# A transformer kernel on one core: second attention tile projected and loaded in another place, maxima subtracted ahead of the transposes

## The chip, the cores and the metric

The kernel runs on one core of one Trainium2 chip. The metric is the device time of one execution in microseconds (us). Before the change three runs gave 993.20, 993.87 and 994.36 us, so the median is 993.87 us. Less is better.

## What is computed

The reference takes 64 images of 3 x 128 x 128 in float32. Each is cut into 64 patches (tokens) of width 192. Then follow, one after the other:

```python
x = layernorm(patches @ patch_w + patch_b) + positions
identity = x
x = gelu(x @ ff1_w + ff1_b) @ ff2_w + ff2_b              # feed-forward, width 768
x = attention(x) + identity                              # 12 heads of 16, 64 tokens
x = gelu(x @ ff1_w + ff1_b) @ ff2_w + ff2_b + x          # the same weights again
h = layernorm(x + attention2(x))                         # 12 heads, the tokens of an image
h = layernorm(h + experts(h))                            # 3 experts, one chosen per image
```

An attention is `softmax(q k^T / 4) v` for each head and image, with a projection before and one behind it.

## The kernel before, in words

All work is split into 8 tiles of 512 tokens (`NT = 8`, `TILE = 512`). The stages run one after the other on all engines: `patch_stage`, `ff_stage` (named ff1 in the program), `att_stage` (at1), `ff_stage` (ff2), `att_stage` (at2), a routing stage, and the experts. The trace's names leave the number out: `ff_` stands for both feed-forwards and `at_` for both attentions, and at1 lies at about 213 to 430 us, at2 at about 569 to 800 us. Tensors between stages go through device memory (y, x2, x3), feature-major, 768 KB a tile.

Products that must be as exact as float32 are made of a high and a low part: `product_fm` (L83) and `product_tm` (L94) issue five matmuls each. ScalarE (ACT) writes the rounded high part of a result, VectorE (DVE) the rest.

**The order of the work is written out by hand.** Each engine has a function per stage, with waits on semaphores, and executes strictly in that order. SyncE (SP) issues most loads from one queue; ScalarE and GpSimd (POOL) issue some.

*Feed-forward.* For tile t and each of six blocks f of 128 hidden columns, TensorE (PE) makes the hidden block (five matmuls), then the second product of the block three places earlier (`LAG = 3`; five matmuls, and in ff2 three more for the residual in the last block). So three second products of the last tile are left over: at `t == NT` the function `body` makes them back to back (the "drain"). ScalarE's `finish` and VectorE's `finish` then write the last output tile, and GpSimd stores it. SP loads tile t into one of two buffers when the second products of tile t-2 are done (`load`, L470).

*Attention, one tile.* A tile has three projections (j = 0, 1, 2, giving keys and queries; `pe_project`, `act_project` L1055, `dve_project` L1171) into a small buffer `at_ks`. From there, DMAs place the pieces into the block-diagonal operands: `place_k` issues 8 transfers of 32 KB (L867) and `place_q` 2 of 128 KB (L874). A tile takes 16 key transfers for j = 0, two `place_q` for j = 1, and 8 key transfers and one `place_q` for j = 2, all issued by SP, in that order. For the first tile GpSimd issues those of j = 2. Attention then goes in four slots a tile (n = 0 to 31), one for 128 tokens. Slot n on TensorE, in this order:

1. `scores(n)`, nine matmuls (L1318 to L1320); they overwrite the only score buffer and so wait for the exponential of slot n-1;
2. transposes of slot n-3's output (L1350, L1351);
3. a projection of a later tile (slots j = 0, 1, 3) or values of the next tile (j = 2); none is left in the last tile;
4. twelve transposes of the exponentials of slot n-1 (L1366), which wait for their low part from GpSimd (`at_el`, L1015);
5. `less_max(n)`: two matmuls (L1327) that subtract each row's maximum, which VectorE has found from the scores (L1208, 12 maxima a row), and free ScalarE's exponential (L1117);
6. values of the second half of the tile (j = 0), then the product of weights and values of slot n-2 (L1386), then the output projection.

*The joint between feed-forward and attention.* The feed-forward is handed `following.first`, pieces of the next attention's first tile, and puts them into its own last tile: the three projections of attention tile 0 before f = 0, 1, 2 (`first_tensor`, `first_scalar`, `first_vector`), and on SP `first_sync`, called behind the load of the last feed-forward tile: small tensors, attention tile 0 into `at_res` (L919), the placements of tile 0 except GpSimd's, and attention tile 1 into `at_x` (L933). The first projection of attention tile 1, `(1, 1, 0)`, comes at the start of the attention stage, behind the first values. There SP first issues the residual of tile 0 (L968, 768 KB), waits for VectorE's part of that projection (`made`), and places tile 1: 16 key transfers, the residual of tile 1, 4 of queries, 8 of keys, 2 of queries. In ff2, SP also streams the experts' weights through `load_piece` and `store_piece`, whose buffers lie where the attention's small tensors go; `pieces_stored` waits for the last of those stores. In ff1 the corresponding wait is for zeros written to the operands (`zeroed`).

## Time and profile before

| what | value |
|---|---|
| median of 3 runs | 993.87 us (993.20 to 994.36) |
| the profiled execution | 1000.72 us, span 999.0 us |
| TensorE busy, instructions | 873.5 us (87%), 7066 matmuls |
| weight loads | 758.4 us (76%) |
| VectorE / ScalarE / GpSimd busy | 691.6 / 556.7 / 351.9 us (69 / 56 / 35%) |
| mean granted TensorE clock | 0.943 |
| chain that ended last | PE 45%, issue 16%, DVE 11%, DMA 8%, ACT 7%, POOL 5%, SPq 4% |

The durations come from the profiled execution, whose span is 1.7 us shorter than its own time (1000.72 us); it was 0.7% slower than the median. A busy TensorE is a modelled figure, as matmuls overlap: the start of the next one is what counts. A wait is printed in brackets before the instruction that ended it, with the releaser. A granted clock of 1.0 is TensorE's 2.4 GHz, 0.5 is 1.2 GHz.

### The profile page before, as it was taken

Reading aid. Unit: us, or ns where it says so; the run is one execution under the profiler, and the core shown is the slowest. Engines: PE = TensorE matmul, PEld = TensorE weight load, DVE = VectorE, ACT = ScalarE, POOL = GpSimd, SP = SyncE. Lnnn points to the kernel's source line nnn. Section 1 sums busy time; section 2 is a strip of 40 time slices with the busy share of each in tenths; the row PEclk is TensorE's granted clock in tenths of the full one; section 3 lists DMA queues with packets and bytes.
Section 4 is the critical chain, followed back from the end, with each engine's and each line's share of the span. In section 5 each row is a group of like instructions: output and inputs, shape, how many; then the busy total and the mean of one; then the engine's idle time right before and its main releaser. Section 6 shows DMA issues by size and latency. Waiting matters only on the chain.

```text
span 999.0 us, 21823 instructions
## 1 busy us (share of the span) xinstructions
PE 873.5 (87%) x7066; PEld 758.4 (76%) x7066; DVE 691.6 (69%) x1624; ACT 556.7 (56%) x932; POOL 351.9 (35%) x379
## 2 busy tenths in 40 slices
PE   6997999986999999789999968999999728999991
PEld 6986888775887878667777758999998627898891
DVE  5999665754666666645787545888888634888885
ACT  4533443554888888733444565777777217556540
POOL 0111100044455555502231253666666400233331
PEclk9998999998999999969899998999999758999996
DMA  7584785465355655625766654455552036667651
GB/s 294 189 291 161 268 338 188 140 192 129 92 138 161 159 157 152 221 73 187 254 235 237 169 155 108 113 138 146 143 135 65 21 98 250 204 248 254 198 184 36
DMA packets 114475, 172.86 MB, mean 173 GB/s; under 512 B 61984, under 2 KB 72544, under 8 KB 109536
## 3 DMA queue, kind: packets, MB, share of 16 engines
q1 hardware_dynamic: 92896, 119.94, 38.6%
q0 software_dynamic: 10944, 32.52, 9.3%
q10 hardware_dynamic: 10560, 19.47, 6.4%
q8 instruction: 39, 0.64, 0.3%
q14 instruction: 36, 0.29, 0.1%
HBM read 94.21 MB, written 40.85 MB: 135 GB/s over the span
## 4 chain that ended last, share of the span: by engine, by line
PE 45%; issue 16%; DVE 11%; DMA 8%; ACT 7%; POOL 5%; SPq 4%; POOLq 2%; DVEq 0%; ACTq 0%
PE at_po L1386 4%; DMA at_x<-y 3%; PE at_pt L1366 3%; SPq L867 3%; DVE pe_xl L262 2%; PE ff_hid L86 2%; POOL at_el L1015 2%; POOL out L1621 2%; PE ff_hid L87 2%; PE ff_acc L665 2%; PE ff_hid L88 2%; PE at_sc L1327 2%; PE ff_hid L90 2%; PE ff_hid L89 2%; PE ff_acc L666 2%
## 5 line engine op out<-in xcount | busy, mean ns | idle before, releaser
L1015 POOL TENSOR_TENSOR at_el<-at_ee,at_eh 128x768 f16<-128x768 f32 x64 | 105.5, 1649 | 151.6 <-ACT at_vt L1085 89.3
L588 ACT ACTIVATE ff_g<-ff_hid,ff_bias 128x512 f32<-128x512 f32 x96 | 65.9, 689 | 105.3 <-PE ff_hid L90 102.8
L1208 DVE TENSOR_REDUCE at_mx<-at_sc 128x12 fp32r<-128x768 f32 x64 | 61.2, 957 | 45.9 <-PE at_sc L1320 44.4
L637 DVE CAST ff_gh<-ff_g 128x512 fp32r<-128x512 f32 x96 | 47.0, 490 | 65.0 <-ACT ff_g L588 63.2
L1386 PE MATMUL at_po<-all_vb,at_et 128*128 128x68 bf16 x1920 | 71.9, 195 | 11.0 <-DVE at_ot L1216 7.6
L639 DVE TENSOR_TENSOR ff_gl<-ff_g,ff_gh 128x512 fp32r<-128x512 f32 x96 | 79.2, 825 | 3.3
L1386 PEld LDWEIGHTS at_po<-all_vb,at_et 128*128 128x128 f16 x1920 | 64.8, 98 | 20.8 <-issue 17.3
L1318 PE MATMUL at_sc<-all_kb,all_q 128*128 128x256 f32 x192 | 59.8, 311 | 18.6 <-DMA all_kb<-at_ks 13.4
L1117 ACT ACTIVATE at_ee<-at_sc 128x768 f32<-128x768 f32 x64 | 51.9, 810 | 42.0 <-PE at_sc L1327 41.6
L1713 ACT ACTIVATE mo_g<-mo_hid,mo_w 128x512 f32<-128x512 f32 x60 | 41.1, 685 | 60.7 <-PE mo_hid L90 43.6
L996 POOL TENSOR_TENSOR all_vb<-at_vt,at_one 64x576 bf16<-64x576 bf16 x64 | 73.0, 1141 | 3.7 <-ACT at_vt L1085 1.2
L1831 PE MATMUL mo_acc<-mo_w,mo_gh 128*128 128x384 f32 x240 | 70.0, 362 | 0.0
L329 PE MATMUL pe_emb<-pe_wh,pe_xh 128*128 128x192 f32 x192 | 55.2, 287 | 11.1 <-DVE pe_xl L262 10.6
L1832 PE MATMUL mo_acc<-mo_w,mo_gl 128*128 128x192 f32 x240 | 60.5, 252 | 0.0
L1320 PE MATMUL at_sc<-all_kb,all_q 128*128 128x256 f32 x192 | 54.9, 286 | 0.0
L1319 PE MATMUL at_sc<-all_kb,all_q 128*128 128x256 f32 x192 | 54.9, 286 | 0.0
L1120 ACT CAST at_eh<-at_ee 128x768 f16<-128x768 f32 x64 | 53.3, 833 | 2.0
L330 PE MATMUL pe_emb<-pe_wl,pe_xh 128*128 128x192 f32 x192 | 53.9, 281 | 0.0
L331 PE MATMUL pe_emb<-pe_wh,pe_xl 128*128 128x192 f32 x192 | 53.8, 280 | 0.0
L1110 ACT ACTIVATE at_ot<-at_po,at_cols 128x128 fp32r<-128x128 f32 x64 | 23.4, 366 | 53.9 <-PE at_po L1351 53.5
L1318 PEld LDWEIGHTS at_sc<-all_kb,all_q 128*128 128x128 f32 x192 | 37.0, 193 | 21.0 <-DMA all_kb<-at_ks 13.6
L1621 POOL DMA_DIRECT2D out<-mo_out x64 | 34.2, 534 | 51.0 <-issue 41.9
(289 smaller groups left out, 2873.5 us busy)
## 6 DMA issues: line engine op xcount, KB each, us to landing
mo_w<-expert_first SPq DMA_DIRECT2D x10, 1539.0 KB, 6.3
mo_w<-expert_second SPq DMA_DIRECT2D x10, 1248.0 KB, 8.4
ff_x<-x SPq DMA_DIRECT2D x16, 768.0 KB, 6.7
all_kb<-at_ks SPq DMA_DIRECT2D x368, 32.0 KB, 2.0
all_q<-at_ks SPq DMA_DIRECT2D x92, 128.0 KB, 3.1
pe_raw<-patches SPq DMA_DIRECT2D x7, 1536.0 KB, 6.8
at_res<-x ACTq DMA_DIRECT2D x12, 768.0 KB, 5.5
x<-pe_out POOLq DMA_DIRECT2D x8, 768.0 KB, 3.9
```

The lines of the kernel that those rows point to most:

```text
L329: nc.tensor.matmul(o, h, w0, start=c == 0, stop=False)
L588: nc.scalar.activation(g[:, n % HB], hid[n % HB][:], ACT.Gelu_apprx_tanh, bias=bias[:, f:f + 1]).then_inc(s_g, 1)
L639: nc.vector.tensor_tensor(gl[:, n % RING], g[:, n % HB], gh[:, n % RING].bitcast(F32), ALU.subtract).then_inc(s_gl, 1)
L996: return lambda dst, src: nc.gpsimd.tensor_tensor(dst, src, ones, ALU.mult)
L1015: nc.gpsimd.tensor_tensor(el[:, j % 2], ee[:, j % 2], eh[:, j % 2], ALU.subtract).then_inc(s_el, 1)
L1208: nc.vector.tensor_reduce(mx[:], s3, AX.X, ALU.max).then_inc(s_mx, 1)
L1318: nc.tensor.matmul(o_, qh, kh, start=g != 1, stop=False, skip_group_check=True)
L1319: nc.tensor.matmul(o_, qh, kl, start=False, stop=False, skip_group_check=True)
L1320: last = nc.tensor.matmul(o_, ql, kh, start=False, stop=True, skip_group_check=True)
L1386: last = nc.tensor.matmul(o_, et[:, j % 2, e, P * hp:P * hp + P], vb[:, uu, :, 3 * jj + v, hp], start=k == 0, stop=k == len(terms) - 1)
L1831: nc.tensor.matmul(o, h, both, start=f == 0, stop=False, skip_group_check=True)
L1832: last = nc.tensor.matmul(o[:, 0], l, both[:, 0], start=False, stop=f == NC - 1, skip_group_check=True)
```

## The change

SP's part of the joint is split in two. `first_load` (small tensors, attention tile 0) is called in the last step of SP's feed-forward loop, ahead of the load of the last feed-forward tile. `first_sync` keeps the placements, and in it the load of attention tile 1, with its wait `input_read`, moves from the end to behind the first 8 key transfers. The projection (1, 1, 0) of attention tile 1 moves into the feed-forward's drain: on TensorE ahead of the last second product, on ScalarE and VectorE ahead of `finish`. The residual of tile 0 is issued by ScalarE behind its first value copy, no longer by SP. And in every slot `less_max(n)` goes ahead of the transposes of slot n-1.

```diff
--- before.py
+++ after.py
@@ -129,7 +129,7 @@
 SIZES = {F32: 4, F32R: 4, I32: 4, BF16: 2, F16: 2}
 Stage = namedtuple("Stage", "sync gpsimd scalar vector tensor")
 Weights = namedtuple("Weights", "parts load hi lo first", defaults=(None,))
-First = namedtuple("First", "sync gpsimd scalar vector tensor")
+First = namedtuple("First", "load sync gpsimd scalar vector tensor")
 Given = namedtuple("Given", "input_read pieces_stored zeroed sums_read")
 Before = namedtuple("Before", "operands_placed input_read values_placed out_read means_done preloaded")
 
@@ -493,6 +493,8 @@
             for t in range(2, NT):
                 for k in range(3 * (t - 2), min(3 * (t - 1), len(spans))):
                     clear(k)
+                if t == NT - 1:
+                    following.first.load(sp)
                 load(t, t % 2)
             return following.first.sync(sp)
 
@@ -520,6 +522,8 @@
             store_piece(t - 1, (t - 1) % 2)
             if t <= 2 * NE:
                 load_piece(t, t % 2)
+            if t == NT - 1:
+                following.first.load(sp)
             if t > 2:
                 load(t, t % 2)
         sp.wait_ge(s_eb, 16 * 2 * NE)
@@ -624,6 +628,7 @@
 
         def body(t, u):
             if isinstance(t, int) and t == NT:
+                following.first.vector(dve, 3)
                 finish(t - 1, 1 - u)
                 return finish_rest(t - 1, 1 - u)
             for f in range(NC):
@@ -671,6 +676,8 @@
         def body(t, u):
             if isinstance(t, int) and t == NT:
                 for f in range(LAG):
+                    if f == LAG - 1:
+                        following.first.tensor(pe, 3)
                     second(t - 1, 1 - u, f + NC - LAG)
                 return
             need(pe, s_ld[u], (t - u) * 8 + 16)
@@ -911,7 +918,7 @@
         n = 3 * t + j + 1
         sp.wait_ge(s_qkl, n if isinstance(t, int) else sp.snap(n))
 
-    def first_sync(sp):
+    def first_load(sp):
 
         (ff.pieces_stored if normed else ff.zeroed)(sp)
         sp.dma_start(cols[:], cols_d).then_inc(s_c0, 16)
@@ -922,20 +929,29 @@
         if normed:
             sp.dma_start(rows[:], rows_d).then_inc(s_c, 16)
             sp.dma_start(sel[:], sel_d).then_inc(s_c, 16)
+
+    def first_sync(sp):
+
         made(sp, 0, 0)
         place_k(sp, 0, 0, 0, 0, s_pl[0])
+        ff.input_read(sp, 0)
+        sp.wait_ge(given[1], 16)
+        sp.dma_start(x[:, 0].bitcast(F32), state_in[:, :, TILE:2 * TILE]).then_inc(s_x[1], 16)
+        place_k(sp, 0, 0, 1, TOK, s_pl[0])
         made(sp, 0, 1)
         place_q(sp, 0, 1, 0, 0, s_pl[1])
         place_q(sp, 0, 1, 1, TOK, s_pl[1])
-        place_k(sp, 0, 0, 1, TOK, s_pl[0])
-        ff.input_read(sp, 0)
-        sp.wait_ge(given[1], 16)
-        sp.dma_start(x[:, 0].bitcast(F32), state_in[:, :, TILE:2 * TILE]).then_inc(s_x[1], 16)
 
     def first_gpsimd(pool):
         made(pool, 0, 2)
         place_q(pool, 0, 2, 2, TOK, s_kp)
         place_k(pool, 0, 2, 2, 0, s_kp)
+
+    def first_residual(eng, k):
+
+        eng.wait_ge(s_v, 1 + k)
+        eng.wait_ge(res_given[k], 16)
+        eng.dma_start(res[:, k].bitcast(F32), state_res[:, :, k * TILE:k * TILE + TILE]).then_inc(s_res0[k], 16)
 
     def sync(sp, following=None):
         for to, src in preload:
@@ -961,15 +977,8 @@
             place_first(t + 1, 1 - u)
             place_rest(t + 1, 1 - u)
 
-        def residual(k):
-
-            sp.wait_ge(s_v, 1 + k)
-            sp.wait_ge(res_given[k], 16)
-            sp.dma_start(res[:, k].bitcast(F32), state_res[:, :, k * TILE:k * TILE + TILE]).then_inc(s_res0[k], 16)
-
-        residual(0)
         place_first(1, 1)
-        residual(1)
+        first_residual(sp, 1)
         place_rest(1, 1)
         body(1, 1)
         with sp.Fori(0, 2) as i:
@@ -1060,7 +1069,8 @@
         if k < 3:
             return act_project(act, 0, 0, k)
         if k == 4:
-            return nc.scalar.activation(warm[:], warm[:], ACT.Exp)
+            nc.scalar.activation(warm[:], warm[:], ACT.Exp)
+            return act_project(act, 1, 1, 0)
         act.wait_ge(s_c, 64 if normed else 32)
         nc.scalar.copy(idr[:].rearrange("p a b -> p (a b)"), idraw).then_inc(s_id, 1)
         nc.scalar.copy(idh[:], idf[:]).then_inc(s_id, 1)
@@ -1147,7 +1157,7 @@
                 value_first(t, 1)
 
         value_first(0, 0)
-        act_project(act, 1, 1, 0)
+        first_residual(act, 0)
         value_second(0, 0)
         value_third(0, 0)
         place_other(0, 0, 0)
@@ -1175,7 +1185,7 @@
     def first_vector(dve, k):
         if k == 0:
             dve.wait_ge(s_c0, 16)
-        dve_project(dve, 0, 0, k)
+        dve_project(dve, *((0, 0, k) if k < 3 else (1, 1, 0)))
 
     def vector(dve, following=None):
         def rest(t, v):
@@ -1254,7 +1264,6 @@
                                             rs[r].rearrange("p (h c) -> p h c", c=2).unsqueeze(3).broadcast_to([TOK, HP, 2, DH]),
                                             ALU.mult).then_inc(s_nm, 1)
         rest(0, 0)
-        dve_project(dve, 1, 1, 0)
         dve.wait_ge(s_c, 64 if normed else 32)
         def body(t, u):
             for j in range(BLK):
@@ -1284,7 +1293,7 @@
 
     def first_tensor(pe, k):
         pe.wait_ge(s_wl, 1 if k == 0 else 2)
-        pe_project(pe, 0, 0, k)
+        pe_project(pe, *((0, 0, k) if k < 3 else (1, 1, 0)))
 
     def tensor(pe):
 
@@ -1354,6 +1363,8 @@
                 pe_project(pe, *project_of(t, u, j))
             if j == 2 and not (isinstance(t, int) and t >= NT - 1):
                 values(t + 1, 1 - u, 0)
+            if not (isinstance(t, int) and t >= NT):
+                less_max(n)
             if not (isinstance(n, int) and not 1 <= n < LASTS + 1):
 
                 pe.wait_ge(s_el, n)
@@ -1365,8 +1376,6 @@
                     for hp in range(HP):
                         last = nc.tensor.transpose(pt[:, e, P * hp:P * hp + P], src[:, (j + 1) % 2, P * hp:P * hp + P], idh[:])
                 last.then_inc(s_t, 1)
-            if not (isinstance(t, int) and t >= NT):
-                less_max(n)
             if j == 0 and not (isinstance(t, int) and t >= NT):
                 values(t, u, 1)
             if not (isinstance(n, int) and not 2 <= n < LASTS + 2):
@@ -1413,14 +1422,13 @@
 
         pe.wait_ge(s_wl, WCH)
         values(0, 0, 0)
-        pe_project(pe, 1, 1, 0)
         pe.wait_ge(s_id, 3)
         tiles(pe, lambda t, u: [slot(t, u, j) for j in range(BLK)], NT, 2)
         if normed:
             image_means(LASTS + 4, 0)
 
     return (Stage(sync, gpsimd, scalar, vector, tensor), Weights(WCH, load_weights, weights_hi, weights_lo,
-                                                                   First(first_sync, first_gpsimd, first_scalar, first_vector, first_tensor)),
+                                                                   First(first_load, first_sync, first_gpsimd, first_scalar, first_vector, first_tensor)),
             Before(operands_placed, input_read, values_placed, out_read, means_done if normed else None, preloaded))
```

## Rows read from the trace of the kernel before

**Rows 1.** the page's busy line of TensorE

```profile
PE 873.5 (87%) x7066; PEld 758.4 (76%) x7066; DVE 691.6 (69%) x1624; ACT 556.7 (56%) x932; POOL 351.9 (35%) x379
```

**Rows 2.** timeline of TensorE, ff1 to at1: start us, us, [idle before <-releaser]

```profile
192.54 0.47 PE L86 MATMUL at_pq<-at_res,at_wh 128*128 128x512 f32 x1 [1.70 <-DMA at_res<-y]
...
212.04 0.39 PE L665 MATMUL ff_acc<-ff_gh,ff_wh 128*128 128x512 f32 x1
...
213.18 0.25 PE L97 MATMUL at_pv<-at_wh,at_res 128*128 128x192 f32 x1
...
216.52 0.50 PE L86 MATMUL at_pq<-at_x,at_wh 128*128 128x512 f32 x1 [2.08 <-DMA at_x<-y]
...
246.74 0.55 PE L1318 MATMUL at_sc<-all_kb,all_q 128*128 128x256 f32 x1 [7.03 <-DMA all_kb<-at_ks]
```

**Rows 3.** timeline of TensorE, ff2 to at2

```profile
546.01 0.47 PE L86 MATMUL at_pq<-at_res,at_wh 128*128 128x512 f32 x1 [1.99 <-DMA at_res<-x]
...
569.59 0.25 PE L97 MATMUL at_pv<-at_wh,at_res 128*128 128x192 f32 x1
...
602.43 0.55 PE L1318 MATMUL at_sc<-all_kb,all_q 128*128 128x256 f32 x1 [6.34 <-DMA all_kb<-at_ks]
```

**Rows 4.** timeline of SyncE's queue, at1 (us are those of issuing all)

```profile
211.00 0.62 SPq L933 DMA_DIRECT2D at_x<-y  x1
...
219.47 11.03 SPq L867 DMA_DIRECT2D all_kb<-at_ks  x16
...
231.25 4.36 SPq L874 DMA_DIRECT2D all_q<-at_ks  x4
...
235.66 7.33 SPq L867 DMA_DIRECT2D all_kb<-at_ks  x8
```

**Rows 5.** windows at1 and at2: busy us (x), granted clock, DMA share, GB/s

```profile
246.74:250.11 3.37, 3.37 (x14) 3.14 (x15) 0.96 (x1) 0.61 (x2) 0.00 (x0) 0.50 0.22 49
...
547.07:550.48 3.41, 3.41 (x10) 2.65 (x9) 0.76 (x2) 1.37 (x2) 0.33 (x1) 0.50 0.61 231
...
602.43:608.51 6.08, 6.08 (x29) 5.23 (x30) 2.53 (x5) 1.30 (x3) 0.00 (x0) 0.50 0.23 49
```

**Rows 6.** timeline of SyncE's queue, ff2 to at2

```profile
537.26 0.55 SPq L470 DMA_DIRECT2D ff_x<-x  x1
...
540.95 0.72 SPq L924 DMA_DIRECT2D at_sel<-sel  x1
...
554.32 2.72 SPq L874 DMA_DIRECT2D all_q<-at_ks  x4
...
574.52 10.81 SPq L867 DMA_DIRECT2D all_kb<-at_ks  x16
```

**Rows 7.** DMA view, windows 537.2:537.85 and 538.5:539: KB, us to landing

```profile
ff_x<-x SPq DMA_DIRECT2D x1, 768.0 KB, 4.8
...
at_res<-x SPq DMA_DIRECT2D x1, 768.0 KB, 7.4
```

**Rows 8.** timeline of ScalarE, first slot of at1

```profile
220.49 0.51 ACT L1085 CAST at_vt<-at_vr 128x384 bf16<-128x384 f32 x1 [1.43 <-POOL at_vr L992]
```

**Rows 9.** timeline of VectorE and TensorE, two slots of at2

```profile
683.09 0.96 DVE L1208 TENSOR_REDUCE at_mx<-at_sc 128x12 fp32r<-128x768 f32 x1
...
689.35 0.96 DVE L1208 TENSOR_REDUCE at_mx<-at_sc 128x12 fp32r<-128x768 f32 x1 [0.37 <-PE at_sc L1320]
...
683.44 0.51 PE L1366 MATMUL at_pt<-at_idh,at_eh 128*128 128x128 f16 x6
...
684.10 0.59 PE L1327 MATMUL at_sc<-at_mx,at_neg 128*128 128x512 f32 x2
...
690.53 0.51 PE L1366 MATMUL at_pt<-at_idh,at_eh 128*128 128x128 f16 x6
```

**Rows 10.** groups of TensorE: at2 616:756, at2 756:798; busy, mean ns, idle before

```profile
L1366 PE MATMUL at_pt<-at_idh,at_eh 128*128 128x128 f16 x132 | 11.2, 221 | 1.1 <-POOL at_el L1015 1.1
...
L1327 PE MATMUL at_sc<-at_mx,at_neg 128*128 128x512 f32 (+1 forms) x8 | 2.3, 375 | 0.5 <-DVE at_mx L1208 0.5
```

## The prediction

> **What bounds the kernel now.** I read the page first: TensorE is busy for 873.5 of 999.0 us [rows 1], so only its waits and its slow clock are worth much. The list of waits, longest first, then shows which of them the change touches, and the timelines at the joints place them. There are three kinds. (a) TensorE waits for attention tile 0 ahead of the first projection inside the last feed-forward tile: 1.70 us in at1 [rows 2], 1.99 us in at2 [rows 3]. (b) It waits for key and query placements ahead of the first scores of tile 1: 7.03 us in at1 [rows 2], 6.34 us in at2 [rows 3]. (c) Behind each long wait the granted clock stands at 0.50, which is 1.2 GHz: for 3.37 and 6.08 us of work [rows 5], that is 1.7 and 3.0 us more than at 2.4 GHz. The slots in between are bound by TensorE: in 140 us of at2 its transposes waited 1.1 us in all for GpSimd [rows 10].
>
> What makes (b) is SP's queue. In at1 it began to place tile 1 at 219.47, when VectorE's part of the projection was there, and issued without a pause: 16 key transfers in 11.03 us, a residual, 4 query transfers in 4.36, 8 key transfers in 7.33 [rows 4], two more query transfers; the scores then began at 246.74, 27.3 us behind the start. In at2 the same took from 574.52 [rows 6] to 602.43 [rows 3], 27.9 us. So whatever starts this chain sooner moves the first scores of tile 1 by as much, until TensorE has no wait left.
>
> **Part 1: the second tile's projection and load.** Five matmuls take 213.18 - 212.04 = 1.14 us [rows 2], and the drain has no pause. The projection goes ahead of the last second product, so at 212.04 in at1. Before it began at 216.52, behind a 2.08 us wait for its input [rows 2], and SP could start 219.47 - 216.52 = 2.95 us later. The same 2.95 gives 214.99: **4.5 us sooner**. In at2 the last second product has 8 matmuls, 8/5 of 1.14 = 1.82 us, and ends where the values begin, 569.59 [rows 3]; so the projection begins at 567.8, SP at 570.7 instead of 574.52: **3.8 us sooner**.
>
> Is the input there? Its load now waits for the second products of tile 6. Between them and 212.04 lie eight groups of five matmuls, 9.1 us, so it is issued at 203.0 instead of 211.00 [rows 4]. The nearest landings are 4.8 and 7.4 us [rows 7], so it is there by 210.4: no wait. Is SP free? Behind 203.0 it issues the load (0.6), 8 key transfers (5.4 by half of 10.81 [rows 6], 7.3 by [rows 4]) and 4 of queries (2.7 [rows 6]): free between 211.7 and 213.6, before 214.99. In at2, where the added wait holds 8 key and 4 query transfers back by more, and two small loads follow, I find a margin of about 1 us. The first scores of tile 0 then wait for queries until about 217, no later than before. ScalarE's copy now waits for tile 0's keys of j = 0, with `finish` queued behind it; they land about when it asks.
>
> What is late next: the last second product, `finish`, the last store and GpSimd's ones come 1.14 us later. ScalarE stood waiting for GpSimd in front of its third value copy at 220.49 [rows 8], and the first exponential is behind that, so the exponential of tile 0's first slot comes about 1 us later. I count nothing: tile 1 has to wait for the queue at the end of those slots, so the first of its 2.5 us of rest (below) cover it, and part 3 brings the exponentials of tile 0 forward. Without that cover it would cost 1 us a stage. The residual: issuing takes SP 0.6 us in a time in which it waits for the projection anyway, so moving it saves nothing there; on ScalarE it takes the place of the projection's copy, which has gone from there. Zero, or up to 0.6 a stage where the margin above is used up.
>
> **Part 2: the first tile ahead of the feed-forward's last load.** In ff1 `first_load` runs right behind the load of tile 6, and no longer waits for the moment at which tile 7 may be loaded, and the zeros landed long ago. So wait (a) goes: **-1.7 us**. In ff2 it has to wait for the last expert store, most of whose landing passes in the wait that the load had anyway (I take 0.5), and six issues, which took from 537.8, the end of the load's own issue, to 541.67 [rows 6], now stand ahead of the load. That load goes from 537.26 to about 541.7, and TensorE needs it at 546.01 - 1.99 = 544.0. With the 4.8 us that it took ahead of the others it lands at 546.5; with the 7.4 us of the transfer that was behind it [rows 7] at 549.1. I take 5.8, since the big transfer ahead has a start of 3 us, not 1.3: 547.5 against 546.0, **+1.5 us**, with bounds of +0.5 and +3.1. The projection itself no longer waits.
>
> The Trainium skill says, in "DMA: Bandwidth & Descriptors", section "Queues, rings and completion order", that each DMA engine consumes the descriptors of one issuer's ring in order. By that the load would sit behind all of the 768 KB and the small tensors, and the sum would be nearer its upper bound of +3.1 than to +0.5. It speaks against this half of the change.
>
> **The clock.** With 4.5 and 3.8 us taken from 7.03 and 6.34, some 2.5 us of wait are left in each stage. Nearest rows: the 1.99 us wait of at2 was followed by 3.41 us at 0.50 [rows 5], the 1.70 us wait of at1 was not. I take one such stretch for each rest: 1.7 us each against 1.7 and 3.0 before, so **-1.3 us**; with none it would be -4.7, with all as before 0.
>
> **Part 3: the maxima first.** The order changes in all 64 slots, the work in none. It costs where the maximum is not ready when the projection ends. The slot of 683.09 is such a one: the maximum ends at 684.05, the transposes had begun at 683.44, and the subtraction followed only at 684.10 [rows 9]. In the new order TensorE stands idle for 684.10 - 683.44 = 0.66 us, which the transposes covered. VectorE had the normalization of an earlier slot in front of the maximum. Of the five such first slots in the middle of at2 this is the worst; the others give 0.45, 0.22, 0.08 and 0.04: +1.4. In the other slots the maximum ends before the transposes began: 690.31 against 690.53 [rows 9]. In the last tile no projection covers it: three slots of at2 in which the subtraction already waited [rows 10] lose 0.66 each, less 0.3 where a GpSimd wait takes it up: +1.7. In at1, without normalization, only the last tile loses: +0.3. The gain is that the subtraction fills a wait for GpSimd: of 1.1 us in at2 [rows 10] 0.7, as much again in at1, where half of it goes to the next wait: 0.5 in all more. Sum: 1.4 + 1.7 + 0.3 - 0.7 - 0.5 = **+2.2 us**. Bounds: 0, if ScalarE's earlier exponentials speed up the ends of both stages by as much, and +5, if the slots with a margin of 0.1 to 0.2 us lose that too.
>
> **The sum.** -4.5 - 3.8 - 1.7 + 1.5 - 1.3 + 2.2 = -7.6 us, against the profiled execution's 1000.72: 993.1. That execution is 0.7% above the median; from the median it gives 993.87 - 7.6 = **986.3 us**.
>
> **The rivals.**
>
> *The placements cease to bind* (0.20). In at1 the 4 query transfers took 4.36 us to issue where others took 2.72, and 8 key transfers 7.33 where half of sixteen is 5.4 to 5.5 [rows 4, 6]: the queue was slowed while two loads of 768 KB were under way. If the earlier chain misses them, 3.5 us more go from each stage, the rests of 2.5 us go, and both slow clocks with them: -7.6 - 5.0 - 3.4 = -16, 978 us. Against it: both loads are triggered by the slots of tile 0, which the chain still meets.
>
> *Half of it is lost in the queue* (0.10). The added wait for tile 6 holds back tile 0's placements, margins of 1 us are gone, tile 0 starts late, and the load in ff2 takes its upper bound: +1.6 and 1.5 a stage, -3 in all, 991 us.
>
> *The exposed maximum makes it slower* (0.08). TensorE would wait for VectorE in every slot. It decides once the maximum ends 0.2 us later, measured at the projection's end, in 56 slots: 56 x 0.2 = 11 us, more than the 9.8 us that the rest brings. If all 32 slots of at2 lost the 0.66 us of the slot in [rows 9], that is 21 us less 1.4 and 1.7 already counted: -7.6 + 18 = +10, 1004 us. For it: VectorE is 69% busy and its copies behind the transposes move back by 0.5 us. Against: those copies run later than the transposes anyway, and the margin of 0.22 us holds.
>
> *The projection isn't earlier* (in the forecast's upper part): if its input came late, TensorE would wait in the drain with the last second product behind it.
>
> **Chances.** Forecast, 981 to 991: 0.62; 978: 0.20; 991: 0.10; 1004: 0.08. The range reaches from 978.5 to 991.5: the bounds of part 2 and 3 upward, and part of the rival below. A measurement of this kernel tells some 0.2% (2 us) from no change. Faster by more than that 0.88, the same 0.05, slower 0.07.
>
> **What would show it.** Right: the first projection in ff1 without a wait; in ff2 the wait moved from `at_res` to `ff_x`, about 3.5 us; SP's first key transfers of tile 1 right behind the projection, 4 to 4.5 us sooner counted from the drain; the waits ahead of the first scores of tile 1 at 2 to 3 us; L1327 waiting for VectorE by some 4 us more, L1366 for GpSimd less. Wrong: waits for the maximum in most slots, a first-scores wait that is still 5 us or zero, or an ff2 load that lands in time.

## The result, and the profile after

The changed kernel takes **979.95 us** (median of 4 runs, 975.28 to 983.68); the kernel before, run beside it on the same chip, 994.12 (993.20 to 996.35). The ratio is 0.9843, 95% interval 0.9806 to 0.9881: faster by 1.2 to 1.9%. The forecast was 986.3, range 978.5 to 991.5; the time lies in the range, 6.4 us below the forecast. The profiled execution took 983.68 us (span 982.0) against 1000.72 (999.0) before, so 17.0 us of span are to be placed. Ratios leave out slow runs, those over 1.5% above the fastest of the same kernel; the only one here is the 987.24 us of kernel 4 below, and it is the one whose profile is shown.

In the changed kernel the scores are L1327 to L1329, the subtraction of the maxima is L1336, the transposes of the exponentials L1377, weights times values L1395. ScalarE's exponential is L1127, the maxima L1218, key and query transfers L874 and L881. First TensorE's busy line of the page, which answers to [rows 1]:

```profile
PE 869.9 (89%) x7066; PEld 760.2 (77%) x7066; DVE 692.3 (70%) x1624; ACT 555.0 (57%) x932; POOL 352.7 (36%) x379
```

It is busy for 3.6 us less, with as many matmuls (a part of them ran at half clock). Most of the gain is in waits.

TensorE's timeline, ff1 to at1, of the changed kernel, beside [rows 2]; the first line is the first projection of attention tile 0, the second the projection of tile 1 in the drain:

```profile
190.56 0.39 PE L86 MATMUL at_pq<-at_res,at_wh 128*128 128x512 f32 x1
...
209.99 0.39 PE L86 MATMUL at_pq<-at_x,at_wh 128*128 128x512 f32 x1
...
215.73 0.55 PE L1327 MATMUL at_sc<-all_kb,all_q 128*128 128x256 f32 x1 [2.17 <-DMA all_kb<-at_ks]
...
222.98 0.38 PE L1327 MATMUL at_sc<-all_kb,all_q 128*128 128x256 f32 x1 [1.83 <-ACT at_ee L1127]
...
234.29 0.50 PE L86 MATMUL at_pq<-at_x,at_wh 128*128 128x512 f32 x1 [1.19 <-DMA at_x<-y]
...
239.72 0.55 PE L1327 MATMUL at_sc<-all_kb,all_q 128*128 128x256 f32 x1 [2.05 <-DMA all_kb<-at_ks]
```

The wait for `at_res` is gone. The 2.08 us wait for `at_x` has turned into 2.17 us ahead of tile 0's first scores, which begin 5.74 us behind the drain's last step, as before (5.73). The wait ahead of tile 1's first scores fell from 7.03 to 2.05 us. New is 1.19 us for the input of tile 2, which ScalarE loads. The same at ff2 to at2, beside [rows 3]:

```profile
533.49 0.79 PE L86 MATMUL at_pq<-at_res,at_wh 128*128 128x512 f32 x1 [2.79 <-DMA ff_x<-x]
...
555.05 0.39 PE L86 MATMUL at_pq<-at_x,at_wh 128*128 128x512 f32 x1
...
561.75 0.36 PE L1327 MATMUL at_sc<-all_kb,all_q 128*128 128x256 f32 x1 [2.46 <-DMA all_kb<-at_ks]
...
567.74 0.38 PE L1327 MATMUL at_sc<-all_kb,all_q 128*128 128x256 f32 x1 [1.87 <-ACT at_ee L1127]
...
580.87 0.74 PE L86 MATMUL at_pq<-at_x,at_wh 128*128 128x512 f32 x1 [3.03 <-DMA at_x<-x]
```

The wait in the last feed-forward tile is now 2.79 us and for `ff_x`, where it was 1.99 for `at_res`. Ahead of tile 1's first scores (586.62) there is none; the chain is ended by tile 2's input, 3.03 us, which ScalarE issued at 572.77 and which took 8.1 us to land. SyncE's queue, at1 and then at2, beside [rows 4] and [rows 6]:

```profile
201.11 0.61 SPq L939 DMA_DIRECT2D at_x<-y  x1
...
212.84 11.60 SPq L874 DMA_DIRECT2D all_kb<-at_ks  x16
```

```profile
527.71 0.55 SPq L470 DMA_DIRECT2D ff_x<-x  x1
...
556.96 1.41 SPq L958 DMA_DIRECT2D all_routing<-route_consts  x1
558.84 11.73 SPq L874 DMA_DIRECT2D all_kb<-at_ks  x16
```

The windows with the clock at 0.50 around the two joints, beside [rows 5] (us, busy us of PE, PEld, DVE, ACT, POOL with counts, granted clock, DMA share, GB/s; PEld is TensorE's weight load). Four stretches of 3.4 us, one of them (215.73) where there was none:

```profile
215.73:219.15 3.42, 3.42 (x13) 3.13 (x14) 1.75 (x3) 0.51 (x1) 2.39 (x5) 0.50 0.82 253
239.63:243.04 3.41, 3.32 (x13) 3.14 (x14) 0.96 (x1) 0.60 (x2) 2.16 (x3) 0.50 0.24 52
533.17:536.59 3.42, 3.10 (x7) 2.48 (x8) 0.00 (x0) 0.50 (x1) 0.72 (x1) 0.50 0.58 220
580.96:584.37 3.41, 3.41 (x13) 2.62 (x14) 0.30 (x1) 1.02 (x2) 0.00 (x0) 0.50 0.45 86
```

What releases SyncE's chain in at2 is ScalarE's and then VectorE's part of the projection:

```profile
557.34 0.69 ACT L1064 ACTIVATE at_ks<-at_pq,at_cols 128x512 fp32r<-128x512 f32 x1 [2.43 <-DMA all_kb<-at_ks]
...
558.06 0.75 DVE L1181 SCALAR_TENSOR_TENSOR at_ks<-at_pq,at_cols,at_ks 128x512 fp32r<-128x512 f32 x1 [3.51 <-ACT at_ks L1064]
```

**Where the 17.0 us lie.** Marks that both timelines have: the start of the drain's last step (before the last second product, at 212.04 in at1 and, 1.82 us ahead of the values, at 567.77 in at2; after the projection, at 209.99 and 555.05), and the start of the scores of slot n (0 to 31 at1, 32 to 63 at2).

| stretch | before, us | after, us | difference | forecast |
|---|---|---|---|---|
| start to the drain of ff1 | 212.04 | 209.99 | -2.05 | -1.7 |
| drain to slot 4 (joint, at1) | 34.70 | 29.73 | -5.0 | -4.5 |
| slots 4 to 31 (rest of at1) | 165.69 | 160.42 | **-5.3** | -0.2 |
| slot 31 to the drain of ff2 | 155.34 | 154.91 | -0.4 | +1.5 |
| drain to slot 37 (joint, at2) | 44.49 | 38.55 | -5.9 | -5.1 |
| slots 37 to 60 (middle of at2) | 144.21 | 144.21 | 0.0 | +0.7 |
| slots 60 to 63 (end of at2) | 17.29 | 18.64 | +1.35 | +1.7 |
| behind slot 63 | 225.24 | 225.55 | +0.3 | 0 |

One row stands out: the rest of at1 gained 5.3 us where the third part was to bring nothing. That is a mechanism that the prediction doesn't have, so four runs (1 to 4) go to it.

### The profile page after: what moved, and what is told of

It is laid out like the page before. It is cut to its first block, busy times and chain, and to the rows that moved or that the text cites. A ratio compares the mean times of both kernels' runs of the same rounds, so it can differ in the third digit from the quotient of the medians.

```text
span 982.0 us, 21823 instructions
## 1 busy us (share of the span) xinstructions
PE 869.9 (89%) x7066; PEld 760.2 (77%) x7066; DVE 692.3 (70%) x1624; ACT 555.0 (57%) x932; POOL 352.7 (36%) x379
## 4 chain that ended last, share of the span: by engine, by line
PE 45%; issue 17%; DVE 14%; DMA 10%; ACT 5%; POOL 5%; POOLq 2%; SPq 1%; DVEq 0%; ACTq 0%
DMA at_x<-y 4%; PE at_po L1395 4%; PE at_pt L1377 2%; DVE pe_xl L262 2%; DMA ff_x<-x 2%; POOL out L1629 2%; PE ff_hid L86 2%; PE at_sc L1327 2%; PE ff_hid L87 2%; PE at_sc L1336 2%; PE ff_hid L88 2%; PE ff_hid L89 2%; PE ff_acc L670 2%; PE ff_hid L90 2%; PE ff_acc L674 2%
## 5 line engine op out<-in xcount | busy, mean ns | idle before, releaser
L1218 DVE TENSOR_REDUCE at_mx<-at_sc 128x12 fp32r<-128x768 f32 x64 | 61.3, 958 | 34.6 <-PE at_sc L1329 33.1
L1395 PE MATMUL at_po<-all_vb,at_et 128*128 128x68 bf16 x1920 | 71.9, 195 | 5.8 <-DVE at_ot L1226 3.1
L1395 PEld LDWEIGHTS at_po<-all_vb,at_et 128*128 128x128 f16 x1920 | 66.1, 98 | 7.8 <-issue 7.0
L1327 PE MATMUL at_sc<-all_kb,all_q 128*128 128x256 f32 x192 | 59.9, 312 | 11.1 <-DMA all_kb<-at_ks 6.7
L1127 ACT ACTIVATE at_ee<-at_sc 128x768 f32<-128x768 f32 x64 | 51.6, 806 | 19.5 <-PE at_sc L1336 19.5
L1181 DVE SCALAR_TENSOR_TENSOR at_ks<-at_pq,at_cols,at_ks 128x512 fp32r<-128x512 f32 x48 | 36.0, 749 | 31.5 <-ACT at_ks L1064 30.7
L1064 ACT ACTIVATE at_ks<-at_pq,at_cols 128x512 fp32r<-128x512 f32 x48 | 33.0, 687 | 41.6 <-PE at_pq L90 39.0
L1329 PE MATMUL at_sc<-all_kb,all_q 128*128 128x256 f32 x192 | 54.9, 286 | 0.0
```

Source lines behind the costliest of these rows:

```text
L1218: nc.vector.tensor_reduce(mx[:], s3, AX.X, ALU.max).then_inc(s_mx, 1)
L1327: nc.tensor.matmul(o_, qh, kh, start=g != 1, stop=False, skip_group_check=True)
L1329: last = nc.tensor.matmul(o_, ql, kh, start=False, stop=True, skip_group_check=True)
L1395: last = nc.tensor.matmul(o_, et[:, j % 2, e, P * hp:P * hp + P], vb[:, uu, :, 3 * jj + v, hp], start=k == 0, stop=k == len(terms) - 1)
```

## The experiments

Ratios are to the kernel before, run beside each kernel on the same chip: 994.72 us (17 runs) for 1, 2, 5 and 8, 996.95 (11 runs) for 6, 7, 9 and 10, 995.47 (11 runs) for 3, 4, 11 and 12. Line numbers of edits are left out.

**1 and 2. The maxima alone, and the joint alone.** The order of the slot was put into the kernel before (1), and taken out of the changed kernel (2). The edit of 1; that of 2 is the same the other way round:

```diff
+            if not (isinstance(t, int) and t >= NT):
+                less_max(n)
             if not (isinstance(n, int) and not 1 <= n < LASTS + 1):
...
-            if not (isinstance(t, int) and t >= NT):
-                less_max(n)
```

> The kernel before with part 3 alone: the maxima are subtracted ahead of the transposes in all 64 slots, nothing else is changed. Theory A (the prediction's part 3): the exposed maxima cost more than the waits for GpSimd bring, +2 us. Theory B (read from the changed kernel's slots): the exponential comes 0.7 us sooner, and with it everything that ScalarE has queued behind it, so that TensorE's waits ahead of the weights-times-values product go too, about 1.3 us in each of at1's middle tiles; 5 us gained in at1, nothing in at2's middle, 1.5 lost at at2's end: -3.5 us. The waits for tile 1's placements stay near 6 to 7 us under both, so a gain within tile 0 is hidden there.

> The changed kernel with the maxima subtracted behind the transposes again: the joint's part alone. Theory A: -9.8 us against the kernel before. Theory B: the joint brought all but 3.5 us of what the profiled execution gained, so about -12 us. A third possibility: the two parts need each other, because a faster tile 0 meets the placements earlier or later; then this and the run with the maxima alone add up to less or more than the changed kernel's gain.

Measured: 1 took 991.4 us, ratio 0.9951 [0.9922, 0.9980]; 2 took 983.95, 0.9872 [0.9826, 0.9917]. The product of the two ratios is 0.9824, the whole change gave 0.9843: within the intervals the parts add up. The maxima, forecast at +2.2 us, are a gain, of 3.3 us by the medians and 4.9 by the ratio; theory B had 3.5. By the medians kernel 2 is 10.8 us faster than the kernel before, between theory A's 9.8 and theory B's 12, and doesn't decide. Where the gain of the maxima lies is seen in the same 22 slots of at1 (5 to 27), in which the clock was 1.00 throughout; windows of 1, of 2, and of the changed kernel (columns as above):

```profile
252.98:384.17 131.19, 125.25 (x1478) 111.21 (x1475) 92.41 (x194) 109.20 (x194) 74.64 (x61) 1.00 0.58 150
```

```profile
246.56:382.75 136.19, 127.01 (x1478) 109.96 (x1475) 92.35 (x194) 109.77 (x193) 74.46 (x60) 1.00 0.56 146
```

```profile
246.85:378.12 131.27, 125.27 (x1479) 111.23 (x1476) 92.40 (x194) 109.25 (x194) 74.70 (x61) 1.00 0.58 150
```

With the maxima first the stretch takes 131.2, behind the transposes 136.2; the kernel before has 135.64 (slots at 253.91 and 389.55). So 4.4 to 5 us come from here, whatever the joint is. Step by step, from the kernel before to the changed one: the six slots j = 1 give 2.9 us (0.48 each, 5.35 to 4.86 in slot 17), slot 7 gives 0.7, and the last slots of four tiles (11, 15, 19, 23) give 0.75. In these four TensorE waits for the next tile's input, 4.5 us before and 3.9 after, and in the nine kernels here that have this order in at1 and full clock in these slots they take 27.3 to 30.2 us, in the kernel before 29.4. So their 0.75 us are not shown to come from the maxima; the 0.48 us of a slot j = 1 are there in each of the ten kernels with this order. At the end of at2 the exposed maximum costs nearly what was forecast (1.7 us): slots 60 to 63 take 18.64 us in 1, 17.28 in 2.

What ended the waits? Groups of that stretch in kernel 2, then in the changed one (busy, mean ns, idle before, releaser):

```profile
L1395 PE MATMUL at_po<-all_vb,at_et 128*128 128x68 bf16 x666 | 24.6, 194 | 1.7 <-DVE at_ot L1226 1.2
...
L1127 ACT ACTIVATE at_ee<-at_sc 128x768 f32<-128x768 f32 x22 | 17.8, 811 | 13.4 <-PE at_sc L1336 13.3
...
L1375 PEld LDWEIGHTS at_pt<-at_idh,at_eh 128*128 128x128 f16 x132 | 7.4, 98 | 5.7 <-POOL at_el L1024 2.9 <-issue 2.7
```

```profile
L1395 PE MATMUL at_po<-all_vb,at_et 128*128 128x68 bf16 x666 | 24.5, 194 | 0.1
...
L1127 ACT ACTIVATE at_ee<-at_sc 128x768 f32<-128x768 f32 x22 | 17.7, 805 | 5.0 <-PE at_sc L1336 5.0
...
L1377 PEld LDWEIGHTS at_pt<-at_idh,at_eh 128*128 128x128 f16 x132 | 7.4, 98 | 2.9
```

ScalarE stood 13.4 us before its exponentials, waiting for the subtraction, and now stands 5.0. Two of TensorE's waits went: the one for GpSimd's low part (`at_el`: 2.9 of the 5.7 us ahead of the weight loads, and none of the 2.9 us that are left there) and the one for `at_ot`, ahead of weights times values. `at_ot` is not made from the exponential, but ScalarE's copies for it stand behind an exponential in its queue. One slot (n = 17, j = 1) shows it. ScalarE (first the exponential of slot 16) and TensorE in kernel 2, whose slot 17 began at 320.88:

```profile
319.12 0.81 ACT L1127 ACTIVATE at_ee<-at_sc 128x768 f32<-128x768 f32 x1 [0.37 <-PE at_sc L1336]
...
323.78 0.37 ACT L1120 ACTIVATE at_ot<-at_po,at_cols 128x128 fp32r<-128x128 f32 x1
```

```profile
323.94 0.51 PE L1375 MATMUL at_pt<-at_idh,at_eh 128*128 128x128 f16 x6 [0.19 <-POOL at_el L1024]
...
324.60 0.57 PE L1336 MATMUL at_sc<-at_mx,at_neg 128*128 128x512 f32 x2
325.31 1.09 PE L1395 MATMUL at_po<-all_vb,at_et 128*128 128x68 bf16 x30
```

and in the changed kernel, whose slot 17 began at 317.82:

```profile
315.58 0.80 ACT L1127 ACTIVATE at_ee<-at_sc 128x768 f32<-128x768 f32 x1
...
320.23 0.37 ACT L1120 ACTIVATE at_ot<-at_po,at_cols 128x128 fp32r<-128x128 f32 x1
```

```profile
320.52 0.49 PE L1336 MATMUL at_sc<-at_mx,at_neg 128*128 128x512 f32 x2
320.84 0.51 PE L1377 MATMUL at_pt<-at_idh,at_eh 128*128 128x128 f16 x6
...
321.75 1.09 PE L1395 MATMUL at_po<-all_vb,at_et 128*128 128x68 bf16 x30
```

Counted from the slot's start, the copy comes at 2.90 and then at 2.41 us, and TensorE's last product at 4.43 and then at 3.93: both 0.5 us sooner. Between the exponential and the copy the profile shows no idle time of ScalarE in either. The Trainium skill says in "PSUM — Partial Sum Buffer", section "Engine vs sequencer instructions", that ScalarE's queue is strictly first in, first out; by that a late exponential delays every copy behind it, and the trace agrees. But two readings remain: the copy is sooner because the exponential of the slot before was (the queue), or the slot gains by filling its own wait for GpSimd. The next pair tells them apart.

**3 and 4. The maxima first in the first slot of a tile only, and in all but the first.** The edit of the changed kernel for 3; 4 has `early = j != 0`:

```diff
+            early = j == 0
+            slot_here = not (isinstance(t, int) and t >= NT)
-            if not (isinstance(t, int) and t >= NT):
+            if slot_here and early:
                 less_max(n)
...
                 last.then_inc(s_t, 1)
+            if slot_here and not early:
+                less_max(n)
```

> The changed kernel with the maxima ahead of the transposes only in the first slot of a tile (j = 0), behind them in the other three. In at1 the third part brought 0.49 us in each second slot (j = 1: the step from its scores to the next went from 5.35 to 4.86 us). Theory A: this comes out of ScalarE's queue. The exponential of slot j = 0 starts sooner, so the copies behind it (at_ot in slot j = 1) are sooner by as much; then this kernel keeps 4.86 in slots j = 1. Theory B: it comes out of slot j = 1 itself, whose subtraction fills the wait for GpSimd; then the step is 5.35 again. In at2 the exposed maximum lies in slots j = 0 and stays, while the 0.39 us gained in slots j = 3 go by theory A, since the exponential of slot j = 2 is late again: the middle (slots 37 to 60) takes 144.2 + 2.0 = 146.2 us. In all by A about 2 to 3 us slower than the changed kernel, by B 4 to 5.

> The changed kernel with the maxima behind the transposes in the first slot of a tile (j = 0) and ahead of them in the other three. Theory A (ScalarE's queue, one slot earlier): slots j = 1 of at1 step by 5.35 us again, so at1's middle (slots 5 to 27, 131.3 us) loses 2.5 to 3; theory B (the slot itself): it stays at 131.3. At2's middle (slots 37 to 60, 144.2 us) loses the exposed maxima of its first slots, 2.6 us, and keeps the 0.39 of slots j = 3: 141.6 us by both. In all about the changed kernel's time by A, 2.5 us less by B.

Measured: 3 took 981.65 us, 0.9884 [0.9850, 0.9919]; 4 took 982.88 (four runs, 972.36 to 987.24), 0.9838 [0.9793, 0.9884]; the intervals overlap, the slots at full clock don't. Slot 17 begins at 315.32 in 3 and at 321.50 in 4. Two rows of ScalarE, then TensorE's, in 3 and then in 4:

```profile
313.09 0.80 ACT L1127 ACTIVATE at_ee<-at_sc 128x768 f32<-128x768 f32 x1
...
317.74 0.37 ACT L1120 ACTIVATE at_ot<-at_po,at_cols 128x128 fp32r<-128x128 f32 x1
...
318.69 0.57 PE L1336 MATMUL at_sc<-at_mx,at_neg 128*128 128x512 f32 x2
319.26 1.09 PE L1399 MATMUL at_po<-all_vb,at_et 128*128 128x68 bf16 x30
```

```profile
319.74 0.81 ACT L1127 ACTIVATE at_ee<-at_sc 128x768 f32<-128x768 f32 x1 [0.38 <-PE at_sc L1336]
...
324.39 0.37 ACT L1120 ACTIVATE at_ot<-at_po,at_cols 128x128 fp32r<-128x128 f32 x1
...
324.21 0.49 PE L1336 MATMUL at_sc<-at_mx,at_neg 128*128 128x512 f32 x2
...
325.92 1.09 PE L1399 MATMUL at_po<-all_vb,at_et 128*128 128x68 bf16 x30 [0.51 <-DVE at_ot L1226]
```

In 3 the slot has its subtraction late again, and the last product still comes at 3.94 us, the step to the next slot is 4.87. In 4 the slot's own subtraction is early, and TensorE waits 0.51 us for `at_ot`; the step is 5.34. So the gain of a slot j = 1 is made in the slot before it: the slot itself (B) is refuted. And it comes through ScalarE's queue (A): the exponential of slot 16 begins 2.23 us ahead of slot 17 in 3 and 1.76 in 4, the copy 2.42 and 2.89 us behind its start, both 0.47 apart, with no idle time of ScalarE between them. All six slots j = 1 from 5 to 25 do so: 4.83 to 4.87 us in 3, 5.19 to 5.34 in 4. Over slots 5 to 27, 3 takes 130.66 and 4 takes 136.61 us, 1.7 of that by an estimate in a stretch of 3.41 us at clock 0.50 (284.55 to 287.97).

In at2 two effects cancel, as each kernel shows with one of them removed (slots 37 to 60, in 3 and then in 4; 144.21 in the changed kernel):

```profile
587.80:733.54 145.74, 143.29 (x1733) 131.20 (x1731) 117.67 (x328) 107.08 (x189) 99.36 (x104) 1.00 0.52 133
```

```profile
600.22:742.18 141.96, 140.99 (x1733) 132.40 (x1731) 118.09 (x328) 107.83 (x190) 100.08 (x104) 1.00 0.53 137
```

The exposed maximum of five first slots costs 144.21 - 141.96 = 2.25 us, and 2.4 us are won in six slots j = 3 (0.4 each). In the kernels of this order and full clock there these five slots take 1.5 to 2.6 us more than in the kernel before. ScalarE's idle time ahead of the exponential fell in at2's middle too, from 15.2 us (616 to 756, kernel before) to 6.4 (597 to 738), but there its copies for `at_ot` had 12.6 us of idle time ahead of them, in at1's middle 4.8, and TensorE waited less for `at_ot`: 0.8 us, in at1's middle 1.2.

**5. In ff2, attention tile 0 loaded a step sooner and the last feed-forward tile ahead of the small tensors.** This asks what the second part costs in ff2. `input` issues attention tile 0, `load` now the small tensors alone.

```diff
@@ ff2, SP's loop @@
+            if t == NT - 1:
+                following.first.input(sp)
             store_piece(t - 1, (t - 1) % 2)
...
-            if t == NT - 1:
-                following.first.load(sp)
             if t > 2:
                 load(t, t % 2)
+            if t == NT - 1:
+                following.first.load(sp)
```

> The changed kernel, but in ff2 attention tile 0 is loaded one step sooner, ahead of the expert stores' last wait, and the load of the last feed-forward tile goes ahead of the small tensors. Theory A: the 2.79 us wait for that last feed-forward tile was made by the loads put ahead of it, so it goes; with it the 3.41 us at half clock that follow, worth 1.7: 3 to 4.5 us faster than the changed kernel. Rival: the wait is paid by the traffic of the store and the expert pieces at this time, and the load lands as late as now: no difference, or the wait moves back to the attention's tile.

Measured: 974.44 us, 0.9773 [0.9728, 0.9818]. TensorE has no wait in the last feed-forward tile of ff2, but one of 1.20 us for the tile before it, where the changed kernel has 0.16: that load now has attention tile 0's right behind it and took 7.8 us to land instead of 6.8. Slots 31 to 32 take 156.83 us, in the changed kernel 561.75 - 400.14 = 161.62. Of these 4.8 us 2.79 are the wait, less the 1.0 that came one tile sooner; what is left I put down to the clock, whose stretches at 0.50 are 6.8 us shorter here, without having it shown. The wait came from what stood ahead of the load in the queue; that the traffic at this time makes it is refuted for the last tile. The placements' wait ahead of tile 1's scores fell to 0.84 and 0.

**6. The first loads behind the last feed-forward load again**, in both feed-forwards.

```diff
+                load(t, t % 2)
                 if t == NT - 1:
                     following.first.load(sp)
-                load(t, t % 2)
```

> The changed kernel with part 2 undone: in both feed-forwards the last tile is loaded first and the attention's first tile behind it. Theory A: in ff1 the wait for the attention's tile is back (1.4 to 1.7 us), in ff2 the wait of 2.8 us for the feed-forward's tile is replaced by one of 1.7 to 2.0 us for the attention's tile: in all 0.5 to 1.5 us slower than the changed kernel before any effect of the clock. Rival: the order in ff2 costs through the half clock behind the longer wait as well, so that undoing part 2 is no loss at all.

Measured: 979.37 us, 0.9822 [0.9776, 0.9867], which can't be told from the changed kernel. The waits for `at_res` are back, 1.23 us in ff1 and 1.66 in ff2; against them stands the wait for `ff_x`, 2.79, which is gone, and with it the 3.41 us at 0.50 behind it. What the second part wins in ff1 it about pays in ff2, so that undoing it is no loss, as the rival had it.

**7. The residual of tile 0 on SP again**, ahead of the 16 key transfers.

```diff
+        first_residual(sp, 0)
         place_first(1, 1)
...
-        first_residual(act, 0)
```

> The changed kernel with one part undone: SP issues the residual of tile 0 again, ahead of tile 1's placements. Theory A (the prediction): SP waits there for the projection anyway, nothing changes: the first key transfers of tile 1 start as long after the projection as in the changed kernel, and the time is within 1 us of it. Rival: the wait for the first values, which now come behind the projection, holds the placements back by 1 to 2 us a stage, and the waits ahead of tile 1 grow by that.

Measured: 979.79 us, 0.9831 [0.9782, 0.9880]: no difference that can be told. But theory A fails on its first half. SyncE now waits for the first values, issues the residual at 214.17 and 556.29, and its chain begins 4.22 and 4.92 us behind the projection instead of 2.85 and 3.79, 1.4 and 1.1 us later, as the rival had it. What the rival expected of it did not follow: the first scores of tile 1 begin 29.79 and 31.81 us behind the projection, in the changed kernel 29.73 and 31.57, since the chain is shorter by about as much (1.3 and 0.9 us). Tile 2's input is waited for by 1.87 and 1.88 us instead of 1.19 and 3.03. So moving that issue to ScalarE does start the chain sooner, and the time shows nothing of it.

**8. The maxima behind the transposes in the last tile** and the slot before it.

```diff
+            early = not (isinstance(t, int) and (t >= NT - 1 or (t == NT - 2 and j == 3)))
+            if early:
                 less_max(n)
...
                 last.then_inc(s_t, 1)
+            if not early and t < NT:
+                less_max(n)
```

> The changed kernel, but in the last tile of each attention, and in the slot before it, where no projection covers the maximum, the subtraction stays behind the transposes. Theory A (each uncovered maximum costs 0.66 us): 5 slots in each stage wait 0.83 us for the maximum in the changed kernel; without this 1.5 to 3 us faster than the changed kernel. Rival: the sooner exponentials at the stages' ends are worth as much as the waits cost: within 0.5 us of the changed kernel.

Measured: 977.33 us, 0.9809 [0.9764, 0.9853]. Slots 60 to 63 take 17.29 us again instead of 18.64; at1's slots 27 to 31 take 22.21 instead of 22.02. Total and changed kernel can't be told apart by the intervals; the 1.35 us are read from the slots.

**9 and 10. All inputs early.** 9 is 5 and 8 together, and has ScalarE load the input of tile 2 at the start of the stage, where it issued the residual; both residuals come later.

```diff
@@ scalar @@
-        first_residual(act, 0)
+        ff.input_read(act, 1)
+        act.wait_ge(given[0], 32)
+        act.dma_start(x[:, 1].bitcast(F32), state_in[:, :, 2 * TILE:3 * TILE]).then_inc(s_xa[0], 16)
...
+            if j == 1 and at_start(t):
+                first_residual(act, 0)
+            if j == 1 and not at_start(t) and not (isinstance(t, int) and t >= NT - 2):
...
@@ sync @@
         place_first(1, 1)
-        first_residual(sp, 1)
         place_rest(1, 1)
+        first_residual(sp, 1)
```

10 is 9 with the load of attention tile 1 issued by ScalarE in the last feed-forward tile.

> A combination: attention tile 0 early in ff2, the maxima late where nothing covers them, and in addition attention tile 2 is loaded by ScalarE at the stage's start, where the residual of tile 0 was, that residual one slot later, and the residual of tile 1 behind all of tile 1's placements instead of ahead of the queries. Theory A (the remaining wait in tile 0 is the transfer of tile 2's input, which is issued late and collides with the placements): the 1.2 to 3.0 us waits for it vanish, and the placements, no longer behind a 768 KB transfer, land 1 to 3 us sooner: 1 to 3 us a stage, and about 971 us. Rival: the traffic is only moved and meets the first placements: the wait ahead of the first scores of tile 1 comes back, and nothing is gained over the two edits alone.

> The kernel with early inputs, and the load of attention tile 1 is issued by ScalarE in the last feed-forward tile, so that SP does not stop in the middle of tile 0's placements. Theory A: the 1.7 to 2.8 us wait ahead of the first scores of tile 0 disappears, but the wait for the first exponential behind it grows by as much, since ScalarE stands behind GpSimd there: the time changes by less than 1 us. Rival: that wait is on the path, or the half clock that follows it in some profiles is, and 2 to 4 us are gained.

Measured: 9 took **968.41 us**, 0.9716 [0.9682, 0.9751]; 10 took 971.19, 0.9741 [0.9707, 0.9775]. TensorE's waits in at1's tile 0 in 9, then in 10 (scores are L1338 in both):

```profile
215.77 0.36 PE L1338 MATMUL at_sc<-all_kb,all_q 128*128 128x256 f32 x1 [2.13 <-DMA all_kb<-at_ks]
...
223.07 0.58 PE L1338 MATMUL at_sc<-all_kb,all_q 128*128 128x256 f32 x1 [1.87 <-ACT at_ee L1134]
...
237.64 1.09 PE L1409 MATMUL at_po<-all_vb,at_et 128*128 128x68 bf16 x30 [0.69 <-DVE at_ot L1237]
```

```profile
217.78 0.59 PE L1347 MATMUL at_sc<-at_mx,at_neg 128*128 128x512 f32 x2 [1.67 <-DVE at_mx L1229]
...
223.31 0.58 PE L1338 MATMUL at_sc<-all_kb,all_q 128*128 128x256 f32 x1 [3.84 <-ACT at_ee L1134]
```

In 9 the waits for tile 2's input and for tile 1's placements are gone in both stages, and from the first scores of tile 0 to those of tile 1 it is 22.79 and 21.32 us instead of 23.99 and 24.87. In 10 the placements of tile 0 are no longer late, but the same time is lost to the maximum and to the exponential, which stands behind the value copies in ScalarE's queue; one of these copies waits 2.52 us for GpSimd in 9 and in 10. Slot 1 begins at 223.31 instead of 223.07, and counted from the projection in the drain at the same time: 13.01 us in 10, 13.00 in 9.

**11 and 12. The best mix, and 9 once more.** 11 is 9 with the maxima behind the transposes also in at2's first slots.

```diff
-            early = not (isinstance(t, int) and ...
+            early = not (normed and j == 0) and not (isinstance(t, int) and ...
```

> The fastest kernel so far (last feed-forward tile, input of tile 2 and residuals moved; maxima behind the transposes in the last tile) with the maxima behind the transposes also in the first slots of at2's tiles. At2's middle 143.9 - 2.6 = 141.3 us, everything else as there: 2 to 2.6 us faster. If the late exponential of slots j = 0 delays ScalarE's copies in at2 as it does in at1, this is given back in slots j = 1, and it is no faster.

> The same kernel as in the run of the early inputs, once more, as the measure for the one before it on the same chip: 968 to 974 us, ratio 0.968 to 0.975 to the kernel before.

Measured: 11 took 970.14 us, 0.9735 [0.9709, 0.9760]; 12 took 970.09, 0.9732 [0.9703, 0.9761]. No difference in the total. In the profiles slots 37 to 47 and 49 to 60 take 128.5 us in 11 and 130.1 in 12, so 1.6 us less as far as it goes; but slots 47 to 49 took 16.9 us in 11 against 13.5, with a 1.48 us wait for `at_out` and a stretch at clock 0.50. The second half of the expectation fails: slots j = 1 of at2 step by 5.88 to 5.89 us in 11 and by 5.87 to 5.90 in 12, so nothing is given back there. Whether 11 gives its 1.6 us away as a rule stays open. Kernel 9 beats both kernels in both measurements: 2.7 to 2.8% below before, 1.1 to 1.3% below the changed one.

## Why the prediction was right, and where it was wrong

**What bounds: right.** The waits ahead of tile 1's scores came from SP's chain, and starting it sooner moved them.

**Part 1: right.** In at1 the chain began 212.84 - 209.99 = 2.85 us behind the drain's last step (forecast 2.95; before 7.43), so 4.6 us sooner, as the 4.5 of the sum. In at2 it began 3.79 us behind it, before 6.75: 3.0 us sooner, not 3.8. SP's queue was free at 558.37, 0.4 us ahead of VectorE's end at 558.81, so the margin held. What was late was ScalarE's part: its copy (557.34) waited 2.43 us for the keys of j = 0 of tile 0, of which the last landed at 557.25, and began 2.29 us behind the projection; in at1 it waited for TensorE alone and began 1.36 us behind it. The prediction had put this at nothing ("they land about when it asks"). It is 0.9 us, and in at2 of runs 5, 9 and 10, where ScalarE waited for TensorE alone, the chain began 2.84, 2.86 and 2.84 us behind the projection. That was made up for: the placements landed 26.4 us behind the start of the chain instead of 27.9, so 585.23 - 555.05 = 30.2 us behind the drain's last step instead of 34.7.

**The residual: right in the time, by another way.** The prediction had SP waiting for the projection anyway. With the residual on SP the chain begins 1.1 to 1.4 us later (run 7), more than the 0.6 that was allowed for, and the first scores of tile 1 are no later for it.

**What is late next: half right.** Rests of 2 to 3 us were forecast. In at1 2.05 us came, for placements. In at2 placements bind no longer, and 3.03 us are waited for tile 2's input. So the rival "the placements cease to bind" came true in at2 by its condition, without its gain, which went to the next load in line. Run 9 takes that load's wait away as well. The exponential of slot 0 came later, as forecast: slot 1 begins 12.99 and 12.69 us behind the drain's last step, before 11.82 and 11.52, so 1.2 us later. The first scores of tile 0 were to be no later than before; that holds in at1, in at2 they begin 6.70 us behind that step for 4.10, hidden by the exponential, as slot 1 is no later for it than in at1. And as forecast part 3 covers it: slots 1 and 2 take 8.41 and 8.39 us together, before 9.51 and 9.52; in run 2, which lacks part 3, 9.53 and 9.51.

**Part 2: right in sign, its size in ff2 too large.** ff1 gave 2.05 us for 1.7: the first projection follows without a wait. In ff2 the wait is 2.79 us for 1.99, so +0.8 and not +1.5. The landing time was right (5.7 for 5.8); the issue was not: the six issues ahead of the load took 524.60 to 527.71, 3.1 us, where I had taken them at 3.9 and the last store's landing at 0.5. The load landed 3.06 us behind the 768 KB in front of it (530.39, 533.45). The Trainium skill's rule that each DMA engine consumes one issuer's descriptors in order ("DMA: Bandwidth & Descriptors", section "Queues, rings and completion order") fits in that it landed last; but by it the sum was to be nearer +3.1, and the measurement is near the lower bound, +0.5. The stretch from slot 31 to the drain came out 1.2 us below even that +0.8; no step of the change explains this, and it stays open.

**The clock: the size was off, in at1.** In at2 it went as assumed: 6.08 us of work at 0.50 before, 3.41 now, so -1.3. In at1 there are two stretches for one, the new one behind the 2.17 us wait ahead of tile 0's first scores: +1.7. I had given a stretch to the waits ahead of tile 1 only.

**Part 3: the failed step.** The sum had 1.4 + 1.7 + 0.3 - 0.7 - 0.5 = +2.2 us. The costs were of the right size: 2.25 us in at2's middle (run 4) for 1.4, and 1.35 at its end for 1.7. Over the whole program TensorE's matmuls wait 9.1 us for the maximum instead of 0.6, so twice the 4 us more that were forecast as a sign; but those in at1's last tile are more than made up for, slots 27 to 31 take 22.02 us for 22.88. The gains were missed: 2.4 us in at2 for 0.7, and 5.1 in the rest of at1 (run 1 takes 160.55 us from slot 4 to 31, before 165.69) for 0.5, of which 0.75 are not shown to be of this part. The step that failed is that the gain is what the subtraction fills of a wait for GpSimd, "where half of it goes to the next wait". The subtraction has a consumer, ScalarE's exponential, which stood waiting for 13.4 us in at1's middle, and all that is behind it in that queue, `at_ot` first, was late with it. Runs 3 and 4 showed that the time of a slot j = 1 there hangs on the order in the slot before. In [rows 9] I had looked at what the subtraction waits for, and never at who waits for it. In [rows 10] I had read at2's matmuls alone, and taken at1 to be as much again. But at1's middle is not bound by TensorE as at2's is: between slots 5 and 27 its matmuls waited 4.5 us for input and 1.7 ahead of weights times values, in at2's 140 us 0 and 0.9. And the weight loads ahead of the transposes stood 2.9 us for GpSimd in each, beside the 1.1 us of the matmuls in [rows 10].

The rival "the exposed maximum makes it slower" is refuted: TensorE waits for it in the last tile of each stage (3.3 us in at2, 738 to 780) and in first slots of at2, not in every slot. "Half of it is lost in the queue" is refuted in at1; in at2 0.8 us went that way, by tile 0's late placements.

By the profiles the sum was short by 9.4 us (17.0 for 7.6): 5.1 in the rest of at1, 1.9 in ff2, 1.3 in the joints, 0.35 in ff1, 0.75 in at2 and behind it. By the medians it was short by 6.6 (994.12 - 979.95 = 14.2 for 7.6).

That the time still lies in the range is in part luck. It is 1.5 us from the lower edge, and that edge was set where it is for a part of the rival in which the placements cease to bind, whose gain did not come. What brought the time there is for the larger part part 3, which was forecast as a loss of 2.2 us and whose bounds of 0 to +5 don't hold a gain at all.

## What to carry to other kernels

When an instruction is moved ahead on one engine, look at who waits for it, and follow what stands behind that consumer in its queue, not only the gap it fills on its own engine. The idle time in front of the consumer shows where to look; it is no price. It fell by 8.4 us in at1's middle beside a gain of 4.4, and by 8.8 in at2's beside one of 2.4; what counts is whether something behind the consumer ends a wait of the bounding engine (`at_ot` here). The time can come back one slot later than where the order was changed, as in at1's slots j = 1, so compare slot by slot with the same slot of a kernel that lacks only that edit. Where a chain is shortened by several us, list every load that the next tile needs, since the wait moves to the next of them (here placements, then tile 2's input, then `at_ot`).
